# Output products of the experts: from fp32 to fp16 parts, with W3 split into halves during the attention

## The edit

W3 is loaded as fp32 into a buffer during the attention, one expert every five heads, cut by GpSimd into an fp16 part and an fp16 remainder, and stored to a tensor in DRAM. The load into the resident weights, in the stage of the gate, reads the parts from there, in the same number of bytes. Per tile, ScalarE copies `hidden` to fp16 (`hid_hi`), VectorE subtracts (`hid_lo`), and TensorE makes three fp16 products per chunk in place of the fp32 one, twelve per tile.

```diff
@@ attention, GpSimd
+            W3_FROM, W3_EVERY = 3, 5
+
+            def load_output(e):
+                pool.dma_start(w3_whole[:], g.w3_rows[e]).then_inc(w3_loaded, 16)
+
+            def split_output(e):
+
+                pool.wait_ge(w3_loaded, 16 * (e + 1))
+                if e:
+                    pool.wait_ge(g.w3_stored, 16 * e)
+                split_step(nc.gpsimd.tensor_copy(w3_parts[:, 0], w3_whole[:]))
+                split_step(nc.gpsimd.tensor_tensor(w3_parts[:, 1], w3_whole[:], w3_parts[:, 0], ALU.subtract))
+                pool.dma_start(g.w3_split[e], w3_parts[:].rearrange("p q f -> p (q f)")).then_inc(g.w3_stored, 16)
+
             for n in range(BH):
                 step(Step(n, n // SLOTS, n % SLOTS, BH, True))
+                e, phase = divmod(n - W3_FROM, W3_EVERY)
+                if 0 <= e < EXPERTS and phase == 0:
+                    load_output(e)
+                if 0 <= e < EXPERTS and phase == 2:
+                    split_output(e)
@@ load_experts (gate)
-    by_row = g.w3_rows.rearrange("e k f -> k e f")
+    by_row = g.w3_split.rearrange("e k f -> k e f")
+    sp.wait_ge(g.w3_stored, 16 * EXPERTS)
     for e in range(0, EXPERTS, 2):
-        sp.dma_start(g.w3[:, e:e + 2].rearrange("k e c d -> k e (c d)"), by_row[:, e:e + 2]).then_inc(loaded, 16)
+        sp.dma_start(g.w3[:, e:e + 2], by_row[:, e:e + 2]).then_inc(loaded, 16)
@@ experts, TensorE
             def output(n, j, reused):
-                pe.wait_ge(hid_done, n + 1)
+                pe.wait_ge(hid_lo_done, n + 1)
                 pe.wait_ge(w3_taken, n + 1)
                 if reused:
                     pe.wait_ge(y_added, n)
-                for k, (at, size) in enumerate(CHUNKS):
-                    last = nc.tensor.matmul(y_ps[:, 0:D], hid[0:size, j, k, :], w3[0:size, j, k, :], start=(k == 0), stop=(k == NC - 1))
+                for k in range(NC):
+                    high, low = hid_hi[:, j, k, :], hid_lo[:, j, k, :]
+                    nc.tensor.matmul(y_ps[:, 0:D], high, w3[0:FC, j, 0, k, :], start=(k == 0), stop=False)
+                    nc.tensor.matmul(y_ps[:, 0:D], high, w3[0:FC, j, 1, k, :], start=False, stop=False)
+                    last = nc.tensor.matmul(y_ps[:, 0:D], low, w3[0:FC, j, 0, k, :], start=False, stop=(k == NC - 1))
                 last.then_inc(y_ready, 1)
@@ experts, ScalarE, after silu and copy_t of a step
+                act.wait_ge(hid_done, s.n + 1)
+                if s.before(S):
+
+                    act.wait_ge(y_ready, s.n - S + 1)
+                nc.scalar.activation(hid_hi[:, j].rearrange("p k t -> p (k t)"), hid[:, j].rearrange("p k t -> p (k t)"), ACT.Copy).then_inc(hid_hi_done, 1)
@@ experts, VectorE, after hidden and take_hidden of a step, ahead of add_residual
             def take_output(e, j):
-                nc.vector.tensor_copy(w3[:, j:j + 1].rearrange("k s c d -> k s (c d)"), g.w3[:, bass.ds(e, 1)].rearrange("k e c d -> k e (c d)")).then_inc(w3_taken, 1)
+                nc.vector.tensor_copy(w3[:, j:j + 1].rearrange("k s q c d -> k s (q c d)"), g.w3[:, bass.ds(e, 1)]).then_inc(w3_taken, 1)
...
+                dve.wait_ge(hid_hi_done, s.n + 1)
+                flat = lambda t: t[:, j].rearrange("p k t -> p (k t)")
+                nc.vector.tensor_tensor(flat(hid_lo), flat(hid), flat(hid_hi), ALU.subtract).then_inc(hid_lo_done, 1)
```

More of the change, by code:

```diff
@@ L578, in attention @@
         split = sem("weights_split")
+        w3_whole, w3_parts = sb("w3_whole", [P, W3]), sb("w3_parts", [P, 2, W3], F16)
+        w3_loaded = sem("w3_loaded")
         def turn_of(k):
@@ L900 @@
 CHUNKS = [(c * FC, min(FC, F - c * FC)) for c in range(-(-F // FC))]
+W3 = len(CHUNKS) * D
 FFN_TILES = T // FT + EXPERTS - 1
@@ L1325, in experts @@
         w_top, w_tail = sb("w_top", [P, S, 2, 2, FP], F16), sb("w_tail", [P, S, 2, FP], F16)
-        w3 = sb("w3", [P, S, NC, D])
+        w3 = sb("w3", [P, S, 2, NC, D], F16)
         rows = g.slot_rows
@@ L1331, in experts @@
         hid = sb("hidden", [FC, S, NC, FT])
+        hid_hi, hid_lo = sb("hidden_hi", [FC, S, NC, FT], F16), sb("hidden_lo", [FC, S, NC, FT], F16)
         y = sb("y", [P, R, D])
@@ L1342, in experts @@
         h_ready, silu_done, hid_done = sem("h_ready"), sem("silu_done"), sem("hid_done")
+        hid_hi_done, hid_lo_done = sem("hid_hi_done"), sem("hid_lo_done")
         y_ready, y_added = sem("y_ready"), sem("y_added")
@@ L1559, in build @@
     g.rel_split = nc.dram_tensor("rel_split", [2, 2, H, HEADS, B, N], F16, kind="Internal").ap()
+    g.w3_split = nc.dram_tensor("w3_split", [EXPERTS, P, 2 * W3], F16, kind="Internal").ap()
     g.token_rows = nc.dram_tensor("token_rows", [T, ROW], F32, kind="Internal").ap()
@@ L1573, in build @@
         g.gate_w = [sb("gate_w_top", [C, EXPERTS]), sb("gate_w_bottom", [C + 1, EXPERTS])]
-        g.gate_loaded = ctx.enter_context(nc.semaphore("gate_loaded"))
+        g.gate_loaded, g.w3_stored = (ctx.enter_context(nc.semaphore(name)) for name in ("gate_loaded", "w3_stored"))
         TOPS = (2 * EXPERTS + 1) * FP
@@ L1595, in build @@
         g.slot_rows = sb("slot_rows", [P, R, ROW])
-        g.w3 = sb("w3_all", [P, EXPERTS, len(CHUNKS), D])
+        g.w3 = sb("w3_all", [P, EXPERTS, 2 * W3], F16)
         gate(nc, g)
```

## The computation

```python
gate = xf @ Wg.T + bg
vals, idx = jax.lax.top_k(gate, 1)
probs = jax.nn.softmax(vals, axis=-1)          # of one value
dispatch = jnp.sum(jax.nn.one_hot(idx, E, dtype=x.dtype) * probs[..., None], axis=1)
h = jax.nn.silu(jnp.einsum('td,efd->tef', xf, W1)) * jnp.einsum('td,efd->tef', xf, W2)
out = jnp.einsum('tef,edf,te->td', h, W3, dispatch)
```

## Baseline

| what | value |
|---|---|
| median of 3 runs | 936.69 us (935.73 to 939.33) |
| the profiled execution's own time | 936.23 us |
| its span | 934.3 us |
| busy: PE, DVE, ACT, POOL | 854.3, 699.6, 580.0, 251.4 us |
| window 780 to 840 us (experts): PE, DVE, ACT, POOL busy, of 60 us | 60.00, 36.47, 16.94, 33.40 us |
| granted TensorE clock in that window | 1.00 |
| copy of slot_t on ACT, 128x512 fp16 (L1434), mean | 591 ns |
| copies on DVE, mean: 1888 fp16 (L1463), 944 fp16 (L1464), 768 fp32 (L1467) | 641, 406, 544 ns |
| DMA issue by GpSimd for a part of W1 or W2 (L676, L672), mean | 571, 530 ns |

### Its profile

How to read it: one execution, slowest core, us unless ns; L and a number is a source line. 1 busy time by engine, 2 the same in 40 slices (tenths; PEclk the granted TensorE clock), 3 DMA queues, 4 the chain that set the end, 5 groups by cost and what they waited for, 6 DMA issues and landing times. The chain is left out here.

```text
span 934.3 us, 25603 instructions
## 1 busy us (share of the span) xinstructions
PE 854.3 (91%) x8750; PEld 476.8 (51%) x8750; DVE 699.6 (75%) x980; ACT 580.0 (62%) x1101; POOL 251.4 (27%) x398
## 2 busy tenths in 40 slices
PE   3889993999999999999999999999979919999995
PEld 1656660333333333333333333333359909999995
DVE  6756455899999999999999999999527685556662
ACT  3556331688888888888888888888844403222221
POOL 3360000001233222210222222321114314555552
PEclk9989665899999999999999999999999758999998
DMA  6334665234443444334444444543043502222210
GB/s 166 85 90 134 265 230 168 69 100 113 116 127 108 123 119 117 108 98 108 111 120 117 118 117 114 135 129 103 4 152 130 169 9 79 81 71 78 83 49 6
DMA packets 68417, 103.28 MB, mean 111 GB/s; under 512 B 19851, under 2 KB 36393, under 8 KB 66834
## 3 DMA queue, kind: packets, MB, share of 16 engines
q1 hardware_dynamic: 59984, 81.78, 29.7%
q0 software_dynamic: 7936, 20.21, 7.7%
q10 hardware_dynamic: 450, 0.66, 0.3%
HBM read 74.43 MB, written 30.05 MB: 112 GB/s over the span
## 5 line engine op out<-in xcount | busy, mean ns | idle before, releaser
L862 DVE TENSOR_REDUCE neg_max<-max_ps 128x1 f16<-128x1024 f32 x384 | 452.2, 1222 | 48.7 <-PE max_ps L716 48.3
L845 ACT ACTIVATE probs<-ring_ps 128x512 f32<-128x512 f32 x768 | 413.4, 595 | 64.6 <-PE ring_ps L748 63.2
L748 PE MATMUL ring_ps<-q_side,k_side 113*128 113x512 f16 x768 | 233.9, 386 | 2.0 <-ACT probs L845 1.6
L760 PE MATMUL out_ps<-probs,values 128*32 128x256 f32 x3072 | 205.6, 385 | 0.1
L760 PEld LDWEIGHTS out_ps<-probs,values 128*32 128x32 f32 x3072 | 80.1, 109 | 110.9 <-ACT probs L845 57.0
L716 PE MATMUL max_ps<-k_side,q_side 48*128 48x256 f16 x1536 | 122.6, 279 | 15.0 <-ACT ident L820 8.9
L633 POOL COPY max_copies<-neg_max 128x32 f16<-128x32 f16 x48 | 10.2, 212 | 391.6 <-DVE neg_max L862 391.6
L716 PEld LDWEIGHTS max_ps<-k_side,q_side 48*128 48x128 f16 x1536 | 49.5, 95 | 114.9 <-issue 67.5
L748 PEld LDWEIGHTS ring_ps<-q_side,k_side 113*128 113x128 f16 x768 | 51.1, 97 | 99.7 <-ACT probs L845 71.6
L1444 ACT ACTIVATE silu<-hid_ps 118x512 f32<-118x512 f32 x39 | 23.3, 597 | 104.0 <-PE hid_ps L1395 104.0
L1486 DVE TENSOR_TENSOR hidden<-hid_ps,silu 118x512 f32<-118x512 f32 x39 | 27.0, 691 | 62.7 <-PE hid_ps L1395 61.2
(11 more groups left out here) (206 smaller groups left out, 1216.3 us busy)
## 6 DMA issues: line engine op xcount, KB each, us to landing
q_side<-rel_split SPq DMA_DIRECT2D x384, 64.0 KB, 2.2
rel_split<-expert_weights SPq DMA_DIRECT2D x12, 1024.0 KB, 5.7
q_side<-qk_split SPq DMA_DIRECT2D x192, 64.0 KB, 2.4
q_side<-qk_split SPq DMA_DIRECT2D x48, 128.0 KB, 2.7
k_side<-qk_split SPq DMA_DIRECT2D x144, 32.0 KB, 1.7
token_rows<-tn_parts SPq DMA_DIRECT2D x8, 512.0 KB, 3.3
expert_weights<-in_w_t POOLq DMA_DIRECT2D x32, 117.2 KB, 2.7
expert_weights<-in_w_t POOLq DMA_DIRECT2D x16, 234.5 KB, 3.2
```

Of the source, the lines that this page charges most:

```text
L748: nc.tensor.matmul(ring_ps[turn_of(k) % BANKS][:], k_side[slot(s)][:, tile * P:(tile + 1) * P], q_side[slot(s)][:, tile // 2, (i % 2) * HA ...
L760: last = nc.tensor.matmul(out_ps[quarter * 2 * HD:(quarter + 1) * 2 * HD, :], values[j][:, tile, :], probs[:, u % 2 * GROUP + 2 * i + quar ...
L845: nc.scalar.activation(probs[:, u % 2 * GROUP + i, :], ring_ps[turn_of(k) % BANKS][:], ACT.Exp).then_inc(exp_done, 1)
L862: nc.vector.tensor_reduce(neg_max[:, j % 2, t:t + 1], max_ps[t % 2][:], AX, ALU.max, negate=True).then_inc(tile_max, 1)
```

## Timing with the edit

Change in run time: -1.1%.

The kernel went from 938.01 us (935.73 to 940.38, 4 runs) to 928.22 us (926.35 to 930.57, 4 runs): ratio 0.9888, 95% interval 0.9862 to 0.9913. It is faster, by 9.8 us.

What follows compares the result with a forecast made beforehand. The prediction took TensorE to bound the expert stage, its tile period falling from 3.82 to 3.46 us. It summed 936.7 - 14 (shorter products) + 1.4 (last tile) = 924 us, with nothing for the attention; range 920.5 to 930 us.

Steps and rivals of the forecast that it cites:

- The size of the product: Expert stage, TensorE: twelve fp16 products take 1.00 us instead of 1.36 us, saving 0.36 us per tile, 14 us over 39 tiles.
- The side work: Expert stage: ScalarE's copy (0.59 us) and VectorE's subtraction (at most 0.69 us) leave VectorE about 0.45 us slack per tile.
- The last tile: End of the expert stage: the last output waits uncovered for copy and subtraction, about 1.4 us more.
- The step that failed: Attention: about 4 us of GpSimd work per affected head fits into its 7.8 us wait per head, costing nothing.
- adverse case: Attention: GpSimd work or its 6.3 MB of DMA delays maxima, 16 heads lose 19 us, ending near 943 us; slower 0.07.

## Review

### Why the prediction was right

**The main cause.** The output product of a tile takes TensorE 0.99 us as twelve fp16 products instead of 1.36 us in fp32, in a stage in which TensorE waits only at its two ends. The tile period fell from 3.82 to 3.45 us, and the stage of the experts, 39 tiles, from 161.3 to 148.0 us. With the fp16 products alone, without ScalarE's copy, VectorE's subtraction and the W3 work in the attention, the stage took 147.6 us; with the copy and the subtraction alone, and the fp32 product, it took 162.7 us and the kernel was as fast as before (ratio 1.0002, 0.9984 to 1.0019). The product is the gain. 3.6 us of it were lost again ahead of the experts, and 9.8 us remained (938.01 to 928.22 us).

**The size of the product.** The prediction priced a product of 192 columns at 0.083 us by scaling the 0.056 us of 128 columns, a saving of 0.36 us per tile. Measured: 0.083 us (twelve from 845.22 to 846.21 us) and 0.37 us. The Trainium skill, "TensorE: Matmul & The Clock Gate", section "Wait — 56ns, not 53.3ns?", gives the distance of two starts at 2.4 GHz as the columns over 2.4 GHz plus about 2.5 ns, an estimate of 82.5 ns for 192 columns; the trace agrees, with 0.99 us for twelve.

**The side work is covered.** The prediction said that VectorE, with the subtraction added, would keep about 0.45 us of slack per tile, and TensorE the lead. VectorE waits 0.20 to 0.55 us for the hidden products in four tiles in a row and is idle in 14.9 of 120 us, 0.43 us per tile; TensorE is busy in 120.00 of 120 us. Taking ScalarE's copy and the subtraction out changed the distance from the first to the last hidden product from 134.4 to 134.2 us.

**The last tile.** Predicted 1.4 us more, because nothing covers its copy and subtraction. Measured: TensorE stands idle for 1.60 us ahead of the last output where it was 0.54 us before, so 1.1 us more; on fp16 products without copy and subtraction it was 0.54 us, too. The 39 tiles at 0.37 us make 14.4 us, and less 1.1 us this is the stage's 13.3 us. Part of the wait was there before: the last output has to wait until VectorE has added the residual of the tile before. In the change this residual stands behind copy and subtraction. First the kernel before, then the change:

```profile
922.45 1.54 PE L1404 MATMUL y_ps<-w,hidden 118*128 118x192 f32 x8 [0.54 <-DVE y L1457]
```

```profile
911.53 0.63 ACT L1479 ACTIVATE hidden_hi<-hidden 118x512 f16<-118x512 f32 x1 [1.31 <-DVE hidden L1519]
912.20 0.69 DVE L1526 TENSOR_TENSOR hidden_lo<-hidden,hidden_hi 118x512 f16<-118x512 f32 x1 [0.70 <-ACT hidden_hi L1479]
912.80 0.35 DVE L1490 TENSOR_TENSOR y<-y_ps,slot_rows 128x192 f32<-128x192 f32 x1
913.30 0.24 PE L1430 MATMUL y_ps<-w,hidden_hi 118*128 118x192 f16 x1 [1.60 <-DVE y L1490]
```

**The step that failed** is that the GpSimd work in the attention, the splitting of W3, would fit into its idle time "and nothing is lost on the path". The work did fit: cast and subtraction took 0.83 and 1.64 us (priced at 0.96 and 1.77), and GpSimd still waits 362.2 us in all before the copies of the maxima. But the attention fell 3.4 us behind the kernel before, in seven of the eight heads in which W3 is split and in one more. About 0.4 us of that, in the heads 5 and 6, is lost with no W3 work in the attention as well; the other 3 us came with it.

What the step missed is that GpSimd's program order also sets when its DMAs go out. The split pushed the loads of W1, W2 and of two tables over 3 us later, into the stretch in which SyncE loads the relative positions of the next head, and the store of 384 KB went out there too. In the five heads in which the trace shows TensorE waiting for these positions, they landed after 2.8 to 4.2 us (before: 2.1 to 2.4 us). With the store moved a head later the attention fell 0.1 us behind; with the W3 split put behind the other loads of the head it fell 0.4 us behind, the same as without any W3 work, and the kernel took 924.09 us (ratio 0.9844, 0.9805 to 0.9884). In the one head in which no load stood behind the store, 0.01 us were lost. So store and pushed loads together, in one stretch, held up the positions, and neither was seen to do so alone. The size is not firm: with the same W3 work and the fp32 product the attention fell only 1.6 us behind, and two heads with both lost nothing. The prediction's adverse case had the DMA in it, but named the row of maxima as what would come late; it was the positions, at a sixth of the price it feared.

**The sum.** Predicted 936.7 - 14 + 1.4 = 924 us. The experts gave 13.3 us net of the last tile where 12.6 was forecast; the attention took about 3.5 us that were put at nothing. What is left of the difference between 924 and 928.2 us, some 1.3 us, is the reference itself, whose median was 938.01 us with a fourth run instead of 936.69 us. The mechanism of the gain was right; that the time lay within 920.5 to 930 us although the attention's loss was missing from the sum is owed to the width of the range.

### What to carry to other kernels

An engine with idle time was free for arithmetic here, not for its place in the order of DMA issues: before work is put ahead of loads in its queue, look at when these loads will go out instead, and at which transfers with a deadline fly then. Putting the new work behind the issues, or its store elsewhere, cost nothing here and took the 3.4 us of delay in the attention down to 0.4 and 0.1 us, in one profiled execution each. Where TensorE sets the pace of a stage, three fp16 products can take the place of one in fp32 with profit (0.99 against 1.36 us here), as long as the making of the parts stays under a tile's period on the other engines.

### What the runs showed of the hardware that was not expected

The granted clock of TensorE falls from 2.4 to 1.2 GHz near the end of the gate, and when it falls moves between executions: gate and routing took 85.1 to 85.6 us in five profiles and 88.2 to 88.7 us in three, with mean clocks of 0.77 and 0.94 in the same ten microseconds of two of them, TensorE busy throughout in both; in the ten microseconds after these the clock is 0.50 in both. The spans of the kernel before vary by up to 6 us from run to run, and how much of that is this clock no trace shows. What moves it stayed open.

VectorE's copy of 1888 fp16 elements, 637 to 652 ns before, took 639 to 935 ns in the change (median 780), without costing time. With the fp16 products alone its median stayed at 642 ns, with ScalarE's copy and VectorE's subtraction alone at 641 ns: the long copies show only where both are in the kernel. Timelines of VectorE and of GpSimd, the change:

```profile
846.12 0.90 DVE L1496 COPY w_top<-expert_weights 128x1888 f16 x1
...
849.48 0.64 DVE L1496 COPY w_top<-expert_weights 128x1888 f16 x1
```

```profile
845.53 1.02 POOL L1395 DMA_INDIRECT out<-y,slot_token  x1 [1.12 <-issue]
846.85 1.06 POOL L1380 DMA_INDIRECT slot_rows<-token_rows,slot_token  x1 [0.31 <-issue]
849.04 1.20 POOL L1395 DMA_INDIRECT out<-y,slot_token  x1 [1.13 <-issue]
```

The copy at 849.48 us lies wholly within one of GpSimd's issues and takes 0.64 us; the one at 846.12 us runs across the 0.30 us between two issues and takes 0.90 us. So it is for 33 of the 35 copies of 785 to 905 us: the nine copies that lie within one issue take 0.64 us, and the 24 that run from one issue into the next 0.72 to 0.94 us, each ending 0.16 to 0.19 us after the next issue began. The Trainium skill, "SBUF — State Buffer", section "Who interferes with whom", says that VectorE and GpSimd share a pair of ports of which one holder shuts the other out for a whole instruction. A copy lengthened by GpSimd's work would fit that, but that issues overlap the short copy as well is not explained by it, and no run here tests it.
